# Building the block table inside the last shared-expert chunk, and a deeper pipeline of expert blocks

## The edit

Three parts come together. (1) The table is computed on 128 partitions, one block per partition (`C_COL` holds 256 times the partition number), inside the last chunk of phase A, between two pieces of VectorE's work; two TensorE transposes turn its two columns into a row in PSUM, which VectorE copies to `table`. (2) The list ends are copied out one step earlier, right after the last chunk's places are known, so that SyncE can send the filling rows before phase A is over. (3) Phase B keeps its buffers where phase A's dead buffers are (rows loaded take the place of `rows`), has 4 buffers for transposed rows, 3 for the first weights and 12 for the targets, and is unrolled 12 times; rows are transposed two blocks ahead and the second product comes two blocks after the first.

```diff
-        XB = place("b", "xb", [P, 4, 2, ROW], F32)
-        XBT = {h: place("b", f"xbt{h}", [P, 2, KD, 2, P], F32R) for h in "hl"}
-        HT = {h: place("b", f"ht{h}", [P, 2, KD, BR], F32R) for h in "hl"}
-        W1 = {h: place("b", f"w1{h}", [P, 2, KD * HR], F32R) for h in "hl"}
-        goal = place("b", "goal", [P, 4, 2], I32)
+        XB = place("b", "xb", [P, 4, 2, ROW], F32, where["rows"])
+        XBT = {h: place("b", f"xbt{h}", [P, 4, KD, 2, P], F32R, where["sw1h"] + ...) ...}
+        W1 = {h: place("b", f"w1{h}", [P, 3, KD * HR], F32R, where["xth"] + ...) ...}
+        HT = {h: place("b", f"ht{h}", [P, 4, KD, BR], F32R, where[f"u{h}"]) for h in "hl"}
+        goal = place("b", "goal", [P, 12, 2], I32, where["gate_u"])
...
 SyncE, phase_b
-                sp.wait_ge(s_table, layer + 1)
+                sp.wait_ge(s_ends, layer + 1)
                 for e in range(E):
                     end = sp.value_load(table[0:1, 2 * PAIRS + e:2 * PAIRS + e + 1], ...)
                     sp.dma_start(lists[bass.ds(end, BR), :], fill[e * BR:(e + 1) * BR, :]).then_inc(s_tail, 16)
+                sp.wait_ge(s_spare, 16)
+                sp.wait_ge(s_table, layer + 1)
                 sp.wait_ge(s_tail, E * 16 * (layer + 1))
-                sp.wait_ge(s_spare, 16)
                 sp.wait_ge(s_scat, 2 * J * 16 * CH * (layer + 1))
...
 TensorE, last chunk of phase A, between hidden(s, par, 2) and hidden(s, par, 3)
+                def table_rows():
+                    pe.wait_ge(s_tcol, layer + 1)
+                    for i in range(2):
+                        ins = pe.transpose(bank[0:1, 7, 256 + i * PAIRS:256 + (i + 1) * PAIRS], blocks[0:PAIRS, i:i + 1],
+                                           ident[0:PAIRS, 0:PAIRS])
+                    ins.then_inc(s_trow, 1)
...
 TensorE, phase_b
-                    if inside(s + 1, PAIRS):
-                        pe.wait_ge(s_xb[slot], turn * 16 + (YW[slot] // 2 * layer + 16))
-                        atleast(pe, s_bl, s + p0)
+                    if inside(s + 2, PAIRS):
+                        pe.wait_ge(s_xb[slot], (q * 3 + (u + 2) // 4) * 16 + (YW[slot] // 2 * layer + 16))
+                        atleast(pe, s_bl, s + (p0 + 1))
+                        if isinstance(s, int) and s == -1:
+                            pe.wait_ge(s_xout, 2 * CH * (layer + 1))
...
-                    if inside(s - 1, PAIRS):
-                        pe.wait_ge(s_hl, s + p0)
-                        atleast(pe, s_yok, s + (p0 - 2))
+                    if inside(s - 2, PAIRS):
+                        pe.wait_ge(s_hl, s + (p0 - 1))
+                        atleast(pe, s_yok, s + (p0 - 3))
...
-                run_steps(pe, step, -1, 4, PAIRS - 3, PAIRS + 1, 4)
+                run_steps(pe, step, -2, 12, PAIRS - 11, PAIRS + 2, 12)
...
 VectorE, phase A
+                def expert_ends():
+                    ch.settle()
+                    dve.tensor_copy(table[:, 2 * PAIRS:2 * PAIRS + E], carry[0:1, :]).then_inc(s_ends, 1)
+
+                def block_table():
+                    n8, m, nb, cb, past = calc[:, 0], calc[:, 1].bitcast(I32), calc[:, 2], calc[:, 3], calc[:, 4:6]
+                    ch.settle()
+                    dve.wait_ge(s_gated, CH * (layer + 1))
+                    ...   # a chain of 10 steps with a wait between each, on 128 partitions x 1 to 16 elements
+                    dve.scalar_tensor_tensor(blocks[:, 0:1], sums[:, 0:1], float(CAP), left,
+                                             ALU.mult, ALU.add).then_inc(s_tcol, 1)
+
+                def table_out():
+                    dve.wait_ge(s_trow, layer + 1)
+                    dve.tensor_copy(table[:, 0:2 * PAIRS], bank[0:1, 7, 256:256 + 2 * PAIRS]).then_inc(s_table, 1)
...
                         low_u(s, 0)
                         low_u(s, 1)
+                        if isinstance(s, int) and s == CH - 1:
+                            block_table()
                         hidden(s, 2)
                         low_u(s, 2)
                         hidden(s, 3)
+                        if isinstance(s, int) and s == CH - 1:
+                            table_out()
...
                         hidden(s + 1, 0)
                         places(s + 1, 1 - par)
+                        if isinstance(s, int) and s + 2 == CH:
+                            expert_ends()
...
-            def block_table(layer):
-                ...   # the same values on one partition, up to 1 x 1136 elements in an instruction, after phase A
...
 VectorE, phase_b: the wait for the buffer of the results moves
-                    if inside(s + 1, PAIRS):
-                        atleast(dve, s_ysc[slot], turn * 32 + YW[slot] * layer)
-                        dve.tensor_copy(goal[:, slot, :], XB[:, slot, :, D].bitcast(I32)).then_inc(s_goal, 1)
+                    if inside(s - 2, PAIRS):
+                        dve.wait_ge(s_yps, s + (p0 - 1))
+                        atleast(dve, s_ysc[slot], (q * 3 + ((u + 2) // 4 - 1)) * 32 + YW[slot] * layer)
+                        dve.tensor_copy(YB[:, slot].rearrange("p b d -> p (b d)"), bank[:, 6 + par, :]).then_inc(s_yok, 1)
+                    if inside(s + 2, PAIRS):
+                        dve.tensor_copy(goal[:, (u + 2) % 12, :], XB[:, slot, :, D].bitcast(I32)).then_inc(s_goal, 1)
```

More of the change, by code:

```diff
@@ L58 @@
 C_ID, C_TRI, C_ONE, C_RESE, C_RESJ = 0, 128, 256, 384, 416
-C_BASE, C_ONE8, C_THR, C_BLK, C_END = 448, 456, 464, 528, 528 + PAIRS
+C_BASE, C_ONE8, C_COL, C_END = 448, 456, 464, 465
 def constants():
@@ L72, in constants @@
     c[:, C_ONE8:C_ONE8 + E] = 1.0
-    c[:, C_THR:C_THR + FULL] = np.arange(FULL) * BR
-    c[:, C_BLK:C_BLK + PAIRS] = np.arange(PAIRS)
+    c[:, C_COL] = p * BR
     n = np.arange(D)[:, None].astype(np.float64)
@@ L202, in build @@
         small = place("a", "small", [P, 15, J, E], F32)
+        calc, blocks = small[:, 0:2].rearrange("p a j e -> p (a j) e"), small[:, 2].rearrange("p j e -> p (j e)")
         slots = place("a", "slots", [P, 2, 2, J], I32)
@@ L212, in build @@
                   2: place("w", "raw_ew2", [P, E, KD, HR], F32, where["uh"])}
-        XB = place("b", "xb", [P, 4, 2, ROW], F32)
-        XBT = {h: place("b", f"xbt{h}", [P, 2, KD, 2, P], F32R) for h in "hl"}
-        HB = place("b", "hb", [P, 2, 2 * HR], F32)
-        HT = {h: place("b", f"ht{h}", [P, 2, KD, BR], F32R) for h in "hl"}
-        W1 = {h: place("b", f"w1{h}", [P, 2, KD * HR], F32R) for h in "hl"}
-        YB = place("b", "yb", [P, 4, 2, D], F32)
-        goal = place("b", "goal", [P, 4, 2], I32)
-        over = place("b", "over", [1, E, FULL], F32)
-        past = place("b", "past", [1, 2, PAIRS, E], F32)
-        line = place("b", "line", [1, 6, PAIRS], F32)
+        XB = place("b", "xb", [P, 4, 2, ROW], F32, where["rows"])
+        XBT = {h: place("b", f"xbt{h}", [P, 4, KD, 2, P], F32R, where["sw1h"] + n * 4 * 4 * KD * BR) for n, h in enumerate("hl")}
+        YB = place("b", "yb", [P, 4, 2, D], F32, where["sw1h"] + 2 * 4 * 4 * KD * BR)
+        W1 = {h: place("b", f"w1{h}", [P, 3, KD * HR], F32R, where["xth"] + n * 4 * 3 * KD * HR) for n, h in enumerate("hl")}
+        HB = place("b", "hb", [P, 2, 2 * HR], F32, where["xth"] + 2 * 4 * 3 * KD * HR)
+        HT = {h: place("b", f"ht{h}", [P, 4, KD, BR], F32R, where[f"u{h}"]) for h in "hl"}
+        goal = place("b", "goal", [P, 12, 2], I32, where["gate_u"])
         WF = {h: place("t", f"wf{h}", [P, KD, 3, D], F32R) for h in "hl"}
@@ L268, in build @@
         s_ops, s_xout, s_scat, s_gated = sem("o_ps"), sem("x_out"), sem("scattered"), sem("gates_ok")
-        s_table, s_tail = sem("table_ok"), sem("tail_rows")
+        s_ends, s_tcol, s_trow, s_table, s_tail = (sem("ends_ok"), sem("table_col"), sem("table_ps"), sem("table_ok"),
+                                                   sem("tail_rows"))
         s_xb = [sem(f"xb_in{i}") for i in range(4)]
@@ L423, in phase_b, with step @@
             def phase_b(layer):
-                def step(n, slot, q):
+                def step(n, u, q):
                     pool.wait_ge(s_yok, n + (PAIRS * layer + 1))
@@ L429, in step @@
                             out=results,
-                            out_offset=bass.IndirectOffsetOnAxis(ap=goal[:, slot, blk:blk + 1], axis=0),
-                            in_=YB[:, slot, blk, :], in_offset=None).then_inc(s_ysc[slot], 16)
-                run_steps(pool, step, 0, 4, PAIRS - 3, PAIRS, 4)
+                            out_offset=bass.IndirectOffsetOnAxis(ap=goal[:, u, blk:blk + 1], axis=0),
+                            in_=YB[:, u % 4, blk, :], in_offset=None).then_inc(s_ysc[u % 4], 16)
+                run_steps(pool, step, 0, 12, PAIRS - 11, PAIRS, 12)
             pool.wait_ge(s_small, 1)
@@ L559, in phase_b, with rows_high, weight_high @@
                 p0 = PAIRS * layer
+                def rows_high(s, u):
+                    act.wait_ge(s_bps, s + (p0 + 3))
+                    atleast(act, s_mm1, s + (p0 - 1))
```

(114 more changed lines are left out.)

5 lines of the change are left out of this document (1 added, 4 removed).

## The program it belongs to

```python
def ffn(x, router_w, router_bias, sw1, sw3, sw2, ew1, ew2):   # 8 experts, top 2, hidden 512 shared, 256 routed
    xf = x.reshape(-1, 256)
    shared_out = silu(xf @ sw1) * (xf @ sw3) @ sw2
    s = sigmoid(xf @ router_w.T)
    _, topk_idx = top_k(s + router_bias, 2)
    s_sel = take_along_axis(s, topk_idx, axis=1)
    gates = s_sel / (s_sel.sum(axis=1) + 1e-9)
    y = gelu(xf @ ew1[e]) @ ew2[e]        # for the two chosen experts e of each token
    return shared_out + sum of gates * y

x = x + 0.5 * ffn(layernorm(x), ...)
x = x + attention(layernorm(x), Wq, Wk, Wv)      # itself x + irfft(cumsum(fk * fv) * conj(fq))
x = x + 0.5 * ffn(layernorm(x), ...)
```

## Baseline

| what | value |
|---|---|
| time, median of 3 | 1777.03 us |
| profiled execution, its time and its span | 1776.33 us, 1774.5 us |
| busy share PE, DVE, ACT, POOL | 81%, 73%, 53%, 48% |
| PE busy in the stretch 1406 to 1460 us (end of phase A of layer 2) | 26.15 of 54 us, granted clock 0.76 |
| PE busy in the stretch 392 to 424 us (the same place of layer 1) | 7.43 of 32 us, granted clock 0.61 |
| PE busy in the stretch 1460 to 1680 us (phase B of layer 2) | 218.50 of 220 us, granted clock 0.99 |
| last indirect write of rows to the lists in layer 2: start, length on POOL | 1425.55 us, 1.22 us |
| from its start to landing, an indirect write of rows as the chain shows it on DMA | 2.43 us |
| last three copies into `yb` of layer 1 on DVE start at | 653.10, 655.90, 657.83 us |
| last indirect write of results of layer 1 starts at | 661.19 us |

### Profiler output for the unedited kernel

The page is one execution under the profiler, slowest core; times in us unless marked ns, Lnnn a source line. Parts: engine busy times, 40 slices in busy tenths (PEclk is TensorE's granted clock), DMA queues, the critical chain, the costliest instruction groups (busy, mean ns, idle before and its releaser), DMA issues.

```text
span 1774.5 us, 34231 instructions
## 1 busy us (share of the span) xinstructions
PE 1440.7 (81%) x9654; PEld 1290.0 (73%) x9655; DVE 1288.7 (73%) x3314; ACT 936.0 (53%) x1436; POOL 854.7 (48%) x992
## 2 busy tenths in 40 slices
PE   1899999984999974888888847999999939999910
PEld 0677777774999974787787835777777839999910
DVE  4678888763777755899999636788888727777757
ACT  3334344323777753888888833333333317777760
POOL 1344444431677662566666523444444406666620
PEclk9899999996999996899999977999999969999965
DMA  8411111114555543111111010111111134555579
GB/s 284 136 50 52 52 49 49 49 49 122 167 161 165 164 125 123 48 48 48 47 47 47 1 36 25 50 49 49 49 52 52 52 95 142 165 167 161 157 255 343
DMA packets 123831, 176.78 MB, mean 100 GB/s; under 512 B 12992, under 2 KB 105040, under 8 KB 123472
## 3 DMA queue, kind: packets, MB, share of 16 engines
q1 hardware_dynamic: 89408, 95.87, 19.4%
q0 software_dynamic: 25920, 71.86, 11.0%
q10 hardware_dynamic: 8448, 8.39, 1.3%
HBM read 95.86 MB, written 86.70 MB: 103 GB/s over the span
## 4 chain that ended last, share of the span: by engine, by line
PE 41%; issue 14%; DVE 14%; POOL 12%; DMA 11%; ACT 5%; SPq 2%; DVEq 1%; POOLq 1%; ACTq 0%
PE bank L670 11%; PE bank L672 11%; PE bank L671 11%; POOL lists L417 7%; DMA lists<-a_rows,a_slots 7%; PE bank L795 3%; DVE X L1179 2%; DMA f_yf<-results 2%; ACT a_rows L534 2%; DVE a_gate_u L1038 2%; PE bank L894 1%; POOL t_fq L478 1%; DVE a_gate_u L1040 1%; ACT a_uh L488 1%; POOL t_fq L472 1%
## 5 line engine op out<-in xcount | busy, mean ns | idle before, releaser
L428 POOL DMA_INDIRECT results<-b_yb,b_goal x284 | 317.1, 1117 | 227.7 <-DVE b_yb L1143 118.8
L417 POOL DMA_INDIRECT lists<-a_rows,a_slots x256 | 257.8, 1007 | 117.5 <-issue 63.3
L488 ACT ACTIVATE a_uh<-a_gate_u 128x512 fp32r<-128x512 f32 x128 | 77.1, 624 | 245.2 <-PE bank L672 192.2
L670 PE MATMUL bank<-a_sw2h,a_uh 128*128 128x256 f32 x512 | 154.7, 302 | 44.0 <-DVE a_xtl L915 36.8
L915 DVE TENSOR_TENSOR b_htl<-b_hb,b_hth 128x512 fp32r<-128x512 f32 x142 | 99.0, 697 | 121.9 <-ACT b_hth L488 121.8
L670 PE MATMUL bank<-b_xbth,b_w1h 128*128 128x256 f32 x568 | 173.4, 305 | 3.9 <-DVE b_w1l L1134 3.7
L671 PE MATMUL bank<-b_xbtl,b_w1h 128*128 128x256 f32 x568 | 161.8, 285 | 0.0
L672 PE MATMUL bank<-b_xbth,b_w1l 128*128 128x256 f32 x568 | 161.6, 285 | 0.0
L670 PE MATMUL bank<-ew_h,b_hth 128*128 x568 | 158.6, 279 | 1.6 <-DVE b_htl L915 1.6
L671 PE MATMUL bank<-ew_l,b_hth 128*128 x568 | 157.7, 278 | 0.0
L672 PE MATMUL bank<-ew_h,b_htl 128*128 x568 | 157.5, 277 | 0.0
(11 more groups left out here) (197 smaller groups left out, 4838.1 us busy)
## 6 DMA issues: line engine op xcount, KB each, us to landing
b_xb<-lists SPq DMA_DIRECT2D x142, 264.0 KB
t_yg<-results SPq DMA_DIRECT2D x32, 512.0 KB, 4.8
f_yf<-results SPq DMA_DIRECT2D x32, 512.0 KB, 10.8
X<-in_L_attn_x SPq DMA_DIRECT2D x16, 512.0 KB, 4.2
out<-X ACTq DMA_DIRECT2D x16, 512.0 KB, 7.3
results<-b_yb,b_goal POOLq DMA_INDIRECT x284
lists<-in_c_fill SPq DMA_DIRECT2D x16, 264.0 KB, 3.3
w_raw_ew<-in_L_ffn_ew SPq DMA_DIRECT2D x2, 2048.0 KB, 14.1
```

The lines of the kernel that those rows point to most:

```text
L417: pool.indirect_dma_start(out=lists, out_offset=bass.IndirectOffsetOnAxis(ap=slots[:, q, k, j:j + 1], axis=0), in_=rows[:, q, j, :], in_of ...
L428: pool.indirect_dma_start(out=results, out_offset=bass.IndirectOffsetOnAxis(ap=goal[:, slot, blk:blk + 1], axis=0), in_=YB[:, slot, blk, : ...
L488: return act.activation(o, i, ACT.Copy)
L670: pe.matmul(o, a("h"), b("h"), start=first, stop=False)
```

## A guess before measuring

A serial hand-over was taken to bound the kernel where the change acts, TensorE phase B itself. Removed hand-over less remainder and table charge, plus small gains, gave 45 us in two layers: 1777 - 45 = 1732 us, range 1724 to 1742.

## Measured

Faster: a run takes 2.8% less time than it did.

The changed kernel takes 1726.63 us, the median of 8 executions (1721.97 to 1730.63), against 1777.18 us of the kernel before, the median of 8 beside it (1773.41 to 1779.51). The ratio is 0.9715 with a 95% interval of 0.970 to 0.973: 50.6 us less. The profiled execution has a span of 1724.4 us (before: 1774.5 us).

A forecast was written before the change was run, and what follows sets the result against it.

The forecast's parts named there:

- What remains after the last product: Between shared-expert and first expert products: transposes, two copies and next transposes stay, 2.5 to 4 of 27.1 us per layer.
- The charge inside the last chunk: Phase A's last chunk: the table's 10 dependent steps make VectorE and TensorE wait, costing 2 to 2.5 us per layer.
- Clock and the end of phase B: Phase B's start and end: no low-clock first product, no last gelu wait (1.5 us), GpSimd returning most of the latter.
- The sum: Per layer 27.1 - 3.3 - 2.3 + 1, given as 22.5 to 23 us less; 45 us in two layers.
- The strongest way to the other side: Phase B unrolled 12 times stalls TensorE 0.5 us in 142 blocks, 71 us; time near 1803 us; chance of slower 0.05.

The follow-up runs named there:

- first pair of traces: The profiled executions of the kernel before and of the changed kernel, nothing else altered: spans of 1774.5 us and 1724.4 us.
- second trace: The kernel before and the changed kernel, each run once more as it is: 1776.55 us and 1727.39 us.

## Looking back

### Why the prediction was right, and what it left out

**The main cause: between the last shared-expert product and the first expert product 27.1 us passed, in which TensorE did four transposes and nothing else, and now 2.7 us pass.** (In layer 1 it was 26.8 us and is 2.9.) In the kernel before, the last shared-expert product of layer 2 ended at 1433.48 us and the first expert product began at 1460.58 us. In between stood the table on one partition (5.1 us), eight filling-row transfers that SyncE issues in 10.1 us and that take 3.4 us to land, and the first block load. In the changed kernel the same two products are at 1409.82 and 1412.48 us. Putting the old hand-over back, with everything else of the change kept, gave 1774.81 us, 2 us below the kernel before. Putting the old steps of phase B back, with the new hand-over kept, gave 1730.94 us, 4 us above the changed kernel. By the one run the hand-over alone is worth 44.5 us, by the other 48.5 of the 50.6 us go with it.

**Which part of the hand-over.** Each half is needed. With only the filling rows sent late the kernel took 1747.95 us, 21.3 us more. With only the table moved behind the last chunk it took 1745.05 us, 18.4 us more, although the table's own steps take 2.1 us: the row of small waits behind it (transposes, copy, list reading, a load of about 3 us) cannot start before it. What the first load now waits for last is the rows themselves: GpSimd's last indirect write starts at 1402.24 us, the first load is issued at 1405.46 us, and the rows stand about 1 us before TensorE asks for them. For the kernel before, the prediction let the last write (start 1425.55 us) land near 1429; with the 2.43 us that the chain shows from start to landing it is 1428, which changes nothing. The Trainium skill, page "DMA: Bandwidth & Descriptors", section "Anatomy of one DMA — SWDGE (gpsimd) path", gives such a transfer a fixed cost of about 2 us, mostly its completion; the 2.4 us from issue to landing here agree with it.

**What remains after the last product: forecast 2.5 to 4 us, measured 2.7 and 2.9.** One round of transposes, a high and a low copy, and the next transposes, as forecast.

**The charge inside the last chunk: forecast 2 to 2.5 us per layer, measured 1.7, and up to 1.2 us more or 1.5 less by the clock.** From the moment when the last chunk's places in the lists are known to the last addition to X the kernel before took 20.5 to 20.7 us and the changed one 22.4 to 23.6, which looks like a charge of 1.7 to 3.1. But up to the first down product (the second product of the shared expert, 48 of which close the chunk) the two differ by 1.7 us in every trace (13.2 against 14.85), with the reason that was given: TensorE's next product waits for the table as well, 1.34 us for VectorE's last step and then 0.28 us for two transposes. The rest lies in the 48 down products behind it, which take 6.0 us at a granted clock of 1.00, 7.5 at 0.77 and 8.7 at 0.65. The kernels with the table outside the chunk show 8.7 us too (old hand-over put back, and table moved behind the chunk, both in layer 2), and with the filling rows late, layer 1 showed 6.0 us and so no charge at all (20.84 us in sum). So the forecast was 0.3 to 0.8 us too high for the table, and that the changed kernel's 22.4 to 23.6 us lie around it is in part luck with the clock. Why the clock is lower in some of these stretches than in others stays open.

**Clock and the end of phase B: forecast a gain of 1 us per layer, measured 0.5 to 1.4.** After its 23 us of idle time TensorE worked in the kernel before at the lower of its two levels (1.2 GHz). Its timeline, with start and length of products of the same form:

```profile
1462.85 0.41 PE L671 MATMUL bank<-b_xbtl,b_w1h 128*128 128x256 f32 x1
...
1465.27 0.28 PE L670 MATMUL bank<-b_xbth,b_w1h 128*128 128x256 f32 x1
```

A product of 0.41 us at 1462.85 has become 0.28 us only at 1465.27. The changed kernel has 0.28 us from 1412.44 us on. The Trainium skill, page "TensorE: Matmul & The Clock Gate", section "What's actually happening", has TensorE's clock fall to half when the engine has been idle and rise again with work; this trace agrees. From the first product to the last copy of a result, phase B became shorter by 3.2 us in layer 2 (234.75 to 231.55) and 2.3 us in layer 1 (234.16 to 231.84). With the old hand-over put back, and so the low clock at its start, but the new depth kept, it took 232.66 us in layer 2 and 233.64 in layer 1: 1.1 and 1.8 us longer than in the changed kernel, 2.1 and 0.5 us shorter than before. So about half of the gain goes with the clock and half with the depth, by one trace each. GpSimd gave 1.8 us of it back: the last three results come within 3 us, and it writes a block in 2.5 us at the end.

```profile
1644.03 0.69 DVE L1182 COPY b_yb<-bank 128x512 f32<-128x512 f32 x1 [1.03 <-PE bank L681]
```

```profile
1645.41 0.96 POOL L426 DMA_INDIRECT results<-b_yb,b_goal  x1 [0.30 <-issue]
1646.67 0.96 POOL L426 DMA_INDIRECT results<-b_yb,b_goal  x1 [0.30 <-issue]
1647.94 0.96 POOL L426 DMA_INDIRECT results<-b_yb,b_goal  x1 [0.30 <-issue]
1649.20 0.96 POOL L426 DMA_INDIRECT results<-b_yb,b_goal  x1 [0.30 <-issue]
```

VectorE's last copy starts at 1644.03 us, but GpSimd's last write only at 1649.20, behind a queue of its own.

**The sum: forecast 45 us, measured 43.5 and 45.9 us from the last places to the last write.** In layer 2 of the first pair of traces 24.4 us went between the last shared-expert product and the first expert product, 1.7 came in the last chunk and 1.4 were gained in phase B: 24.1 us. In layer 1 it is 23.9 less 2.5 (with 0.9 by the clock) and plus 0.5: 21.8 us. The time was 1732 us by forecast and 1726.6 us on the chip. The rest is not in the stretches that the change touches, and the forecast had it at nothing: 2.8 us on average in phase A of layer 2, and 0.5 to 0.6 us each in phase A of layer 1, in the attention and in the final combination, by the means of two traces each; these last three are small beside the 3 us by which the attention's stretch differs between traces of one kernel.

The first pair of traces differs by 3.7 us in phase A of layer 2, and it lies in three of its 15 stretches from one chunk's places to the next: 23.5 against 21.3 us, 22.2 against 21.3, and 22.2 against 21.0. With the last two of them goes TensorE's clock: 17 and 18 products of 128x256 take 0.36 us or more, mostly 0.41, instead of 0.28 in the kernel before, 2 in the changed one. In the first of them, on the chain of waits of the kernel before, one indirect write took nearly twice its time to land; the second trace of that kernel has it at the same place (4.52 us), and on the chain of neither trace of the changed kernel does one of this phase take over 2.8 us. With phase B's old steps put back, a write of 3.99 us stands in the same chunk, which takes 22.8 us there. The write of 4.55 us, and one of the usual length behind it:

```profile
1136.79 4.55 DMA lists<-a_rows,a_slots
...
1146.59 2.43 DMA lists<-a_rows,a_slots
```

So the 2.8 us go in part with a clock that fell or did not fall in single chunks and in part with one late write. The clock is not all: one chunk of the changed kernel's second trace took 22.2 us with only 2 such products. What decides these in programs that do the same work there stays open; nothing was run that isolates it.

**The strongest way to the other side did not come.** It was a stall of TensorE, 0.5 us in each of 142 blocks or 71 us, in a body unrolled 12 times with its longer distances between blocks. It would have shown in phase B; there TensorE is busy 228.00 of 228.00 us in layer 2.

### What to carry to other kernels

When a serial piece stands between two stages that are both bound by the same engine, its worth is read from the time that the engine loses between its own products, here 27.1 us, and not from the busy time of the piece (the table's steps took 5.1 us before and 2.1 us after). Every link has to be moved ahead: with either the table or the filling rows left behind, 18 to 23 of 50 us were lost again. A deeper pipeline in a stage whose bounding engine is already full gave 2 to 6 us, and the queue of the next engine took part of it back. Before a difference of 1 us is put down to an edit, look at the granted clock of the same stretch in both traces: here the clock alone moved one stretch of 48 products between 6.0 and 8.7 us.

### What the runs showed of the hardware that was not expected

- The same 48 down products took 6.0, 7.5, 8.4 or 8.7 us in different traces and layers, at granted clocks of 1.00, 0.77, 0.68 and 0.65, with the same idle time of about 3.5 us before them. In layer 2 of the changed kernel they are 0.21 us apart up to 1405.93 us and 0.12 us apart from 1406.12 us.
- Phase A of layer 2, with the same instructions in all kernels, took 348.0 to 351.7 us. A share of the difference stayed with the kernel from trace to trace (351.7 and 350.8 before, 348.0 and 348.9 after): most of it lies in chunks in which 14 to 18 products ran at the lower clock, and in the chunk with one write that landed in 4.5 us instead of 2.43.
- Two blocks of distance instead of one left the sum of both layers' stretches almost as it was with the old hand-over (572.3 us against 570.8 and 569.5 us before), although the median came out 2 us lower.
